# A score phase on tiles split in high and low float32r parts, and a mask row fetched group by group

**Profiler page.** How to read it: one execution, slowest core, us unless ns; L and a number is a source line. 1 busy time by engine, 2 the same in 40 slices (tenths; PEclk the granted TensorE clock), 3 DMA queues, 4 the chain that set the end, 5 groups by cost and what they waited for, 6 DMA issues and landing times. The chain is left out here.

```text
span 2133.6 us, 49248 instructions
## 1 busy us (share of the span) xinstructions
PE 2029.3 (95%) x17632; PEld 1866.4 (87%) x17632; DVE 1357.8 (64%) x3638; ACT 1140.6 (53%) x4102; POOL 621.1 (29%) x577
## 2 busy tenths in 40 slices
PE   6999989999989999999978999989999899998999
PEld 5899988999889977888867999989999889997999
DVE  5666666767656633445366766776666676766665
ACT  4555565565644434535345555655555656565344
POOL 2322242332434400101022322432222432224343
PEclk9999999999989999999998999999999999999999
DMA  4200001000040020000002000011000020000000
GB/s 142 85 0 0 0 6 65 11 5 10 1 130 13 1 79 6 11 10 5 11 6 84 11 10 5 1 40 46 0 0 0 6 70 6 10 5 2 10 16 15
DMA packets 37107, 49.93 MB, mean 23 GB/s; under 512 B 10369, under 2 KB 31873, under 8 KB 35713
## 3 DMA queue, kind: packets, MB, share of 16 engines
q1 hardware_dynamic: 36562, 47.20, 7.0%
q10 hardware_dynamic: 432, 1.21, 0.1%
HBM read 46.31 MB, written 2.10 MB: 23 GB/s over the span
## 5 line engine op out<-in xcount | busy, mean ns | idle before, releaser
L510 POOL TENSOR_TENSOR Pr<-Pr,rsum 128x512 f32<-128x512 f32 x352 | 371.4, 1064 | 1239.1 <-DVE rsum L956 1239.0
L610 ACT ACTIVATE Pr<-psS,negmax 128x128 f32<-128x128 f32 x1408 | 499.3, 397 | 143.4 <-DVE negmax L947 143.3
L1279 PE MATMUL psG<-hTh,WAh 128*128 128x256 f32 x1088 | 334.3, 307 | 10.7 <-DVE hTl L915 4.1
L610 ACT ACTIVATION_READ_ACCUMULATOR Pr<-psS,negmax 128x1 f32 x1408 | 334.6, 238 | 0.0
L1280 PE MATMUL psG<-hTl,WAh 128*128 128x256 f32 x1088 | 314.1, 289 | 0.0
L1281 PE MATMUL psG<-hTh,WAl 128*128 128x256 f32 x1088 | 314.1, 289 | 0.0
L1317 PE MATMUL psS<-ident,Pr 128*128 128x128 f32 x1408 | 220.5, 286 | 48.3 <-POOL Pr L510 48.2
L1279 PE MATMUL psO<-WBh,Oh 128*128 128x256 f32 x896 | 261.3, 292 | 0.6 <-DVE Ol L965 0.6
L1281 PE MATMUL psO<-WBh,Ol 128*128 128x256 f32 x896 | 253.6, 283 | 0.0
L1280 PE MATMUL psO<-WBl,Oh 128*128 128x256 f32 x896 | 253.5, 283 | 0.0
L961 DVE COPY big<-psS 128x512 f32<-128x512 f32 x320 | 216.2, 686 | 52.1 <-PE psS L1317 49.8
(11 more groups left out here) (171 smaller groups left out, 4572.1 us busy)
## 6 DMA issues: line engine op xcount, KB each, us to landing
cRaw<-in_ctx SPq DMA_DIRECT2D x32, 192.0 KB, 2.4
raw<-in_L_xattn_Wq SPq DMA_DIRECT2D x3, 1024.0 KB, 5.0
raw<-in_L_xattn_Wo SPq DMA_DIRECT2D x3, 1024.0 KB, 11.6
raw<-in_L_xattn_a_Wq SPq DMA_DIRECT2D x2, 1024.0 KB, 5.4
raw<-in_L_xattn_a_Wo SPq DMA_DIRECT2D x2, 1024.0 KB, 14.1
cRaw<-in_ctx SPq DMA_DIRECT2D x32, 64.0 KB, 2.2
raw<-in_L_xattn_ff_Wp SPq DMA_DIRECT2D x1, 2048.0 KB, 8.2
raw<-in_L_xattn_Wq SPq DMA_DIRECT2D x1, 2048.0 KB, 7.3
```

What stands on the lines that cost most here:

```text
L510: pool.tensor_tensor(p4, p4, rsum[:, i % 4, :].unsqueeze(2).to_broadcast([P, 4, P]), ALU.mult).then_inc(p_ready, 1)
L610: ins = act.activation(Pr[:, i % 4, h * P:(h + 1) * P], scores[:, h * P:(h + 1) * P], ACT.Exp, bias=negmax[:, i % 4, h:h + 1], accum_out=e ...
L1279: pe.matmul(ps, lh, rh, start=start, stop=False)
```

**Old kernel.**

| what | value |
|---|---|
| median of 3 runs | 2132.12 us (2130.78 to 2132.26) |
| the profiled execution: time, span | 2135.43 us, 2133.6 us |
| TensorE (PE) busy | 2029.3 us, 95% of the span |
| TensorE weight loads (PEld) busy | 1866.4 us, 87% |
| VectorE (DVE) busy | 1357.8 us, 64% |
| ScalarE (ACT) busy | 1140.6 us, 53% |
| GpSimd (POOL) busy | 621.1 us, 29% |
| first and last scores of the phase (L1497, L1501) | start at 818.1 us and 1070.7 us |

**Task.**

```python
Q = (img_embed @ Wq).reshape(B, -1, H, D).transpose(0, 2, 1, 3)
K = (sent_embed @ Wk).reshape(B, -1, H, D).transpose(0, 2, 1, 3)
V = (sent_embed @ Wv).reshape(B, -1, H, D).transpose(0, 2, 1, 3)
score = jnp.einsum('bhqd,bhkd->bhqk', Q, K) / math.sqrt(D)
mask = (atten_mask != 0)[:, None, None, :]
score = jnp.where(mask, score, -jnp.inf)
attn = jax.nn.softmax(score, axis=-1)
ctx = jnp.einsum('bhqk,bhkd->bqhd', attn, V).reshape(B, -1, H * D)
out = ctx @ Wo + img_embed
# then a layer norm over the features, with gamma and beta
```

**Change tried.** The tiles and the context's operands of this phase become high and low parts in float32r (`TTh`, `TTl`, `cAh`, `cAl`, `cBh`, `cBl`). Each score matmul becomes three passes: high by high, high by low, low by high; shapes stay. ScalarE rounds the high parts and VectorE subtracts the low parts, and a bank of `psG` is now freed by VectorE's subtraction. `TTh` and `TTl` take the place of `big` (`parts` is laid over it), so that the whole mask no longer fits, and its 256 values for a group are fetched before each group.

```diff
@@ -229,6 +229,8 @@
         WAh, WAl = sb("WAh", [P, 6 * CH], F32R), sb("WAl", [P, 6 * CH], F32R)
         WBh, WBl = sb("WBh", [P, 2 * CH], F32R), sb("WBl", [P, 2 * CH], F32R)
         raw = sb("raw", [P, 8 * CH])
+        with nc.sbuf_tensor("parts", [P, 8 * CH], F32R) as parts:
+            pass
         big = sb("big", [P, 8 * CH])
         Oh, Ol = sb("Oh", [P, 2 * CH], F32R), sb("Ol", [P, 2 * CH], F32R)
         hTh, hTl = sb("hTh", [P, 2, GT], F32R), sb("hTl", [P, 2, GT], F32R)
@@ -260,14 +262,15 @@
         GE, Uf = Pr[:, :, 0:GT], Pr[:, :, GT:2 * GT]
 
 
-        TT = big[:, 8 * GT:20 * GT].rearrange("p (m n) -> p m n", m=12)
-        cA = big[:, 20 * GT:21 * GT]
-        cB = big[:, 21 * GT:23 * GT].rearrange("p (b e n) -> p b e n", b=2, e=2)
-        cU = big[:, 0:2 * GT].rearrange("p (b n) -> p b n", b=2)
+        TTh = parts[:, 0:12 * GT].rearrange("p (m n) -> p m n", m=12)
+        TTl = parts[:, 12 * GT:24 * GT].rearrange("p (m n) -> p m n", m=12)
+        cU = big[:, 24 * GT:26 * GT].rearrange("p (b n) -> p b n", b=2)
+        cAh, cAl = parts[:, 28 * GT:29 * GT], parts[:, 29 * GT:30 * GT]
+        cBh, cBl = [c[:, :, :].rearrange("p b (e n) -> p b e n", e=2) for c in (cTh, cTl)]
 
         R1, R2, R3 = sb("R1", [P, 2, D]), sb("R2", [P, 2, D]), sb("R3", [P, 2, D])
 
-        mask_row = big[0:1, 24 * GT:24 * GT + B * P].bitcast(I32)
+        mask_row = big[0:1, 30 * GT:31 * GT].bitcast(I32)
         mask_tile = WBh[:, 12 * P:12 * P + GT]
         mask_added = mask_tile[0:1, :]
         ones_top = sb("ones_top", [P, P], F32R)
@@ -310,6 +313,7 @@
         z_ready = sem("z_ready")
         x_turned = sem("x_turned")
         c_turned = sem("c_turned")
+        tiles_rounded = sem("tiles_rounded")
         cu_copied = sem("cu_copied")
         turn_step = sem("turn_step")
         s_full = sem("s_full")
@@ -441,9 +445,15 @@
                 sp.dma_start(cRaw[:, :, 0:DC], src).then_inc(context_loaded, 16)
                 sp.dma_start(cRaw[:, :, DC:2 * P], src[:, :, P:DC]).then_inc(context_loaded, 16)
 
+            def load_mask(g):
+                if not opens(g):
+                    sp.wait_ge(mask_ready, g)
+                sp.dma_start(mask_row, t["mask_BxS2_if1"][bass.ds(2 * g, 2), :].rearrange("b n -> (b n)").unsqueeze(0)).then_inc(mask_loaded, 16)
+
             def body(ph, g, left):
                 nxt = prepared(ph, g, left)
                 if KIND[ph] == L1 and left:
+                    load_mask(g + 1)
                     load_context(ph, g + 1)
                 elif nxt and KIND[nxt[0]] == CROSS:
                     load_context(*nxt)
@@ -478,7 +488,7 @@
                     sp.wait_ge(pre_turned, H1)
                     load_weights(ph + 1)
                     sp.wait_ge(pre_full, 2 * H1)
-                    sp.dma_start(mask_row, t["mask_BxS2_if1"].rearrange("b n -> (b n)").unsqueeze(0)).then_inc(mask_loaded, 16)
+                    load_mask(0)
                 groups(sp, body, ph)
             sp.wait_ge(stored, 16 * GROUPS)
 
@@ -589,7 +599,9 @@
                 ps = psG[k]
                 act.wait_ge(g_full, use + 1)
                 if KIND[ph] == L1:
-                    act.activation(cA[:, b * P:(b + 1) * P], ps[:, 0:P], ACT.Copy).then_inc(c_turned, 1)
+                    act.activation(cBh[0:DB, b, 0, :], ps[0:DB, P:2 * P], ACT.Copy)
+                    act.activation(cBh[DB:P, b, 1, :], ps[DB:P, P:2 * P], ACT.Copy)
+                    act.activation(cAh[:, b * P:(b + 1) * P], ps[:, 0:P], ACT.Copy).then_inc(c_turned, 1)
                 else:
                     act.activation(cTh[:, :, b * P:(b + 1) * P], ps[:, 0:GT].rearrange("p (c n) -> p c n", c=2),
                                    ACT.Copy).then_inc(c_turned, 1)
@@ -792,8 +804,8 @@
             def drain_t(u, use, k):
 
                 act.wait_ge(g_full, use + 1)
-                act.activation(TT[:, 2 * u:2 * u + 2, :], psG[k][:, :].rearrange("p (m n) -> p m n", m=2),
-                               ACT.Copy, scale=D1 ** -0.5).then_inc(g_drained[k], 1)
+                act.activation(TTh[:, 2 * u:2 * u + 2, :], psG[k][:, :].rearrange("p (m n) -> p m n", m=2),
+                               ACT.Copy, scale=D1 ** -0.5).then_inc(tiles_rounded, 1)
 
             def round_product(n):
 
@@ -921,8 +933,10 @@
                 dve.wait_ge(g_full, use + 1)
                 dve.wait_ge(c_turned, 2 * context_preps_before(ph, g) + b + 1)
                 if KIND[ph] == L1:
-                    dve.tensor_copy(cB[0:DB, b, 0, :], ps[0:DB, P:2 * P])
-                    dve.tensor_copy(cB[DB:P, b, 1, :], ps[DB:P, P:2 * P]).then_inc(g_drained[k], 1)
+                    dve.tensor_tensor(cAl[:, cols], ps[:, 0:P], cAh[:, cols].bitcast(F32), ALU.subtract)
+                    dve.tensor_tensor(cBl[0:DB, b, 0, :], ps[0:DB, P:2 * P], cBh[0:DB, b, 0, :].bitcast(F32), ALU.subtract)
+                    dve.tensor_tensor(cBl[DB:P, b, 1, :], ps[DB:P, P:2 * P], cBh[DB:P, b, 1, :].bitcast(F32),
+                                      ALU.subtract).then_inc(g_drained[k], 1)
                 else:
                     dve.tensor_tensor(cTl[:, :, cols], ps[:, 0:GT].rearrange("p (c n) -> p c n", c=2),
                                       cTh[:, :, cols].bitcast(F32), ALU.subtract).then_inc(g_drained[k], 1)
@@ -941,6 +955,12 @@
                 if not opens(g):
                     dve.wait_ge(pv_done, quads_before(L1PH, g))
                 dve.tensor_copy(cU[:, :, 0:DC], cRaw[:, :, 0:DC]).then_inc(cu_copied, 1)
+
+            def low_tiles(g, u, use, k):
+
+                dve.wait_ge(tiles_rounded, 6 * g + u + 1)
+                dve.scalar_tensor_tensor(TTl[:, 2 * u:2 * u + 2, :], psG[k][:, :].rearrange("p (m n) -> p m n", m=2), D1 ** -0.5,
+                                         TTh[:, 2 * u:2 * u + 2, :].bitcast(F32), ALU.mult, ALU.subtract).then_inc(g_drained[k], 1)
 
             def maxima(ph, g, i, scores):
 
@@ -1127,6 +1147,10 @@
                         for n in range(start, end):
                             norm_part(*nxt, n)
 
+                def next_tiles(u):
+                    if left:
+                        low_tiles(g + 1, u, ub + at(f"T{u}"), at(f"T{u}") % 2)
+
                 def last_norm(start, end):
 
                     if not opens(g):
@@ -1142,27 +1166,34 @@
                 score_maxima(ph, g, 3)
                 reciprocals(ph, g, 2)
                 last_norm(5, 7)
+                next_tiles(0)
                 low_u(0)
                 last_norm(7, 9)
                 reciprocals(ph, g, 3)
                 if left:
+                    dve.wait_ge(mask_loaded, 16 * g + 32)
                     write_mask(g + 1)
+                next_tiles(1)
                 low_u(1)
                 last_norm(9, POST_PARTS)
                 if left == 0:
                     dve.wait_ge(post_done, B - 2)
+                next_tiles(2)
                 norms(0, 6)
                 low_u(2)
                 norms(6, 16)
                 add_stream(0)
+                next_tiles(3)
                 low_u(3)
                 if left:
                     turn_c_batch(ph, g + 1, 0, ub + at("C0"), 1)
+                    next_tiles(4)
                 else:
                     turn_x(*nxt, (ub + at("X0"), 1))
                 add_stream(1)
                 if left:
                     turn_c_batch(ph, g + 1, 1, ub + at("C1"), 0)
+                    next_tiles(5)
                     copy_context(g + 1)
                     score_maxima(ph, g + 1, 0)
                 else:
@@ -1195,8 +1226,7 @@
 
             def write_mask(g):
 
-                dve.tensor_scalar(mask_added, mask_row[:, bass.ds(g * GT, GT)], 0, NEG, ALU.is_equal,
-                                  ALU.mult).then_inc(mask_ready, 1)
+                dve.tensor_scalar(mask_added, mask_row, 0, NEG, ALU.is_equal, ALU.mult).then_inc(mask_ready, 1)
 
             def low_product(n):
 
@@ -1235,8 +1265,9 @@
                     low_product(2 * H1 - 2)
                     low_product(2 * H1 - 1)
 
-                    dve.memset(cB[0:DB, :, 1, :], 0.0).then_inc(cb_zeroed, 1)
-                    dve.memset(cB[DB:P, :, 0, :], 0.0).then_inc(cb_zeroed, 1)
+                    for c in (cBh, cBl):
+                        dve.memset(c[0:DB, :, 1, :].bitcast(F32), 0.0).then_inc(cb_zeroed, 1)
+                        dve.memset(c[DB:P, :, 0, :].bitcast(F32), 0.0).then_inc(cb_zeroed, 1)
                     dve.wait_ge(ident_ready, 2)
                     dve.memset(ones_top[:, :].bitcast(F32), 0.0).then_inc(ones_ready, 1)
                     dve.memset(mask_tile.bitcast(F32), 0.0).then_inc(ones_ready, 1)
@@ -1245,6 +1276,8 @@
                     turn_x(ph, 0, (G_BASE[ph] - 12, 0))
                     turn_c(ph, 0, (G_BASE[ph] - 10, 0))
                     copy_context(0)
+                    for u in range(6):
+                        low_tiles(0, u, G_BASE[ph] - 8 + u, u % 2)
                     dve.wait_ge(mask_loaded, 16)
                     write_mask(0)
```

(15 more changed lines are left out.)

**Estimate beforehand.** The prediction took TensorE to bound the phase: 5 us saved on 256-column scores, 14 us lost on 128-column ones, 9 us net lost, plus 2 us in the opening, gave 2143 us as likeliest, range 2122 to 2162 us.

**Outcome.** The kernel now needs 1.1% more time.

The changed kernel took 2156.11 us (2155.23 to 2157.37, 4 runs) beside 2132.19 us for the kernel before: ratio 1.0114, interval 1.0096 to 1.0131. Run again later it took 2148.36 us beside 2131.21: ratio 1.0082, interval 1.0069 to 1.0096. The two sets differ in TensorE's granted clock: its mean over a run was 0.973 to 0.974 of full speed in the four runs of the first set and 0.975 to 0.980 in the five of the later one (2151.8 us at 0.975, 2145.22 us at 0.980).

What follows compares the result with a forecast made beforehand.

Steps and rivals of the forecast that it cites:

- TensorE bounds the phase, so the scores go straight into the time: In the phase, TensorE was busy 34.57 of 35 us at full clock, so score time on it adds directly.
- The scores cost 9 us net: Score matmuls of the phase: 5 us saved at 256 columns, 14 us lost at 128, 9 us net lost.
- 5 us saved on the 256-column matmuls: 64 score matmuls of 256 columns: three float32r passes take 0.35 us instead of 0.43, 0.08 saved each.
- 14 lost on the short ones: 128 score matmuls of 128 columns: three passes take 0.33 us instead of 0.22, 0.11 lost each.
- a pass was estimated at 0.11 us: Short score passes: loading 128 weight columns takes 0.11 us, which the columns of a short pass can't hide.
- the float32 matmul was taken at 0.22 us everywhere: Scores before the change: two float32 matmuls of 128 columns take 0.44 us, 0.22 each.
- In the loop the banks have other work between their uses: In the phase's loop, after the opening, the banks have other work between uses; no time was added for waits.
- VectorE has room on average: In the phase, VectorE was busy only 16.01 of 35 us, so six extra subtractions a group should fit.
- The opening adds 2 us: Phase's opening: tiles come back to back, their banks wait for ScalarE and VectorE in turn; may add 2 us.

**Why the prediction was right in its direction and wrong in its size.**

The change makes the kernel slower because its 384 float32r score passes of 128 columns each wait for a weight load of 128 columns. Such a pass takes 0.103 us, three of them 0.31, where one float32 matmul took 0.22. With half of the moving columns a pass still took 0.097 us; with half of the weight columns it took 0.060. With one float32 matmul on the high parts in place of these passes alone, all else changed, the kernel took 2136.55 us beside 2133.9 before; the changed kernel took 2156.11 beside 2132.19, and in a later set 2148.36 beside 2131.21. The forecast was 11 us more than before, 9 for the scores and 2 for the opening; the scores came out as forecast, and what was missing is a late bank in the loop, half of the opening, and the clock.

- **TensorE bounds the phase, so the scores go straight into the time: right.** TensorE is busy 34.16 of 35 us in the loop after the change. The group's period went from 35.08 to 36.67 us, and 1.1 of these 1.6 us are the four quads of scores.
- **The scores cost 9 us net: right.** Estimated were 5 us saved on the 256-column matmuls and 14 lost on the short ones. The 32 quads went from 64.2 to 72.9 us, 8.7 more. Six short passes take 0.62 us at each of a quad's two places, where two float32 matmuls took 0.44, or 0.36 where the next quad's mask matmul in float32r follows: about 13 us over the 64 places. The 256-column passes gave back only 0.08 and 0.03 us a quad, 3.5 us; the mask matmul gave 1 us. There is some luck in it: a pass was estimated at 0.11 us and took 0.103, the float32 matmul was taken at 0.22 us everywhere and cost 0.18 in some places, and the two misses nearly cancel.
- **"In the loop the banks have other work between their uses": failed.** This put the loop's waits at nothing. The product of the second batch with the output weights takes the bank of the turned context; it waited 0.41 us for VectorE's subtraction in each of the seven groups that make tiles for a next one, and started 0.48 us later than before the change, 3.4 us in all. The prediction checked that VectorE has room on average (16 of 35 us busy) and not when each bank comes free: this one had come free at 950.89 us for a use at 951.02, and now ScalarE's three roundings and VectorE's three subtractions stand in a row before it. This was read from the traces; no run took it away.
- **The opening adds 2 us: too small by half.** From the phase's first transposes to the first mask matmul it took 14.79 us before and 18.44 and 19.06 in two profiles of the changed kernel, about 4 us more. Of these 2.8 to 3.0 are TensorE's waits for VectorE, which has two more clears of 0.27 us, six context subtractions in place of four copies, and six tile subtractions in front of what TensorE needs next. The rest goes with the granted clock of the opening, 0.81 and 0.82 where it was 0.88 before.
- **Nothing was set aside for the clock: this was left out.** In the first profile of the changed kernel the granted clock was 0.51 just behind the opening's last wait, and the first three quads took 10.05 us; in a second profile, with the same wait, the clock was full and they took 6.87. So 3.2 us came and went between two profiles of one kernel. The Trainium skill ("TensorE: Matmul & The Clock Gate", section "What's actually happening") says that the number of slow matmuls of one kernel varies from run to run. These two profiles agree, with 0.51 and 1.00 behind one and the same wait.

In the second profile the phase, from its first transposes to the last mask matmul, is 281.97 us long against 265.54 before, 16.4 us more: 8.7 for scores, 3.4 for the bank, 4.3 for the opening. That is close to what the later set measured, 2148.36 - 2131.21 = 17.2 us.

The 23.9 us of the first set hold some 7 us more, which go with the granted clock. All four of its runs had a mean granted clock of 0.973 to 0.974, and the five later ones 0.975 to 0.980. Its profile is 9.1 us longer than the second one: 3.0 before the phase, 2.6 in it and 3.6 behind it, so 6.5 us of it lie in code that the change doesn't touch. What lowered the clock in that set, and whether the change makes that likelier, stays open.

**What to carry to other kernels.**

Before a matmul is split in passes, count its weight loads: three passes load weights three times, where a float32 matmul of this kernel shows two loads, and a pass with fewer moving columns than the load takes is paid by the load (0.103 us for 128 by 128 here), so a split that gains at 256 columns loses at 128. A distance between starts that doesn't halve with the moving columns, and halves with the weight columns, is the sign. When a bank's release moves to another engine, follow that engine's order up to the next use of each bank; its mean load does not show a late release. And where the same kernel's sets lie 8 us apart, look at the granted clock of each run before the difference is put down to the change.

**What the runs showed of the hardware.**

A pass of 128 weight columns in float32r came every 0.117 us with 256 moving columns, 0.103 with 128 and 0.097 with 64, and every 0.060 us with 64 weight and 128 moving columns. At the half clock six passes of 128 by 128 took 826.66 - 825.49 = 1.17 us, 0.195 each, so the short passes slow with the clock. A float32 matmul of 128 columns took 0.22 us, and 0.18 where a float32r matmul followed two of them. The granted clock behind one and the same wait of one kernel was 0.51 in one profile and 1.00 in another, and the kernel's time followed the clock's mean over a run: 2157.37 us at 0.973, 2145.22 at 0.980.
